# A graph convolution stage that reports its sums once per two groups

**Profiler page.** The page is one execution under the profiler, slowest core; times in us unless marked ns, Lnnn a source line. Parts: engine busy times, 40 slices in busy tenths (PEclk is TensorE's granted clock), DMA queues, the critical chain, the costliest instruction groups (busy, mean ns, idle before and its releaser), DMA issues. The chain is left out here.

```text
span 2563.8 us, 47112 instructions
## 1 busy us (share of the span) xinstructions
PE 2195.8 (86%) x12457; PEld 1818.3 (71%) x12458; DVE 1443.7 (56%) x4035; ACT 836.4 (33%) x2320; POOL 1613.0 (63%) x2085
## 2 busy tenths in 40 slices
PE   6968767778888866668799999999989999995998
PEld 5746655556665644448599999867769999994998
DVE  9865444436554644447622223289977888886111
ACT  2512222222222211116233333345544444441333
POOL 4767777777777777770265556377857777760333
PEclk9988899888887778685799999999989999996999
DMA  5233333333333333333143343232221111111222
GB/s 169 84 112 101 100 102 102 100 102 101 102 102 101 102 103 101 101 97 128 38 125 112 114 140 110 97 114 88 86 74 40 49 45 47 49 44 59 36 37 30
DMA packets 139023, 227.28 MB, mean 89 GB/s; under 512 B 26923, under 2 KB 99456, under 8 KB 138946
## 3 DMA queue, kind: packets, MB, share of 16 engines
q0 software_dynamic: 56240, 142.70, 20.0%
q1 hardware_dynamic: 81186, 82.10, 9.6%
q10 hardware_dynamic: 1520, 1.58, 0.2%
HBM read 174.97 MB, written 51.30 MB: 88 GB/s over the span
## 5 line engine op out<-in xcount | busy, mean ns | idle before, releaser
L945 POOL DMA_INDIRECT all_XN<-h_table,l_srcI x782 | 773.6, 989 | 243.7 <-issue 233.3
L1152 PE MATMUL gcn_acc<-all_XN,gcn_hot 128*128 128x256 f32 x796 | 255.5, 477 | 128.9 <-DMA all_XN<-h_table,l_srcI 115.0
L1152 PE MATMUL gcn_acc<-all_XN 128*128 128x256 f32 x768 | 244.1, 473 | 121.9 <-DMA all_XN<-h_table,l_srcI 105.0
L1152 PEld LDWEIGHTS gcn_acc<-all_XN,gcn_hot 128*128 128x128 f32 x796 | 178.2, 235 | 189.0 <-issue 110.1
L1152 PEld LDWEIGHTS gcn_acc<-all_XN 128*128 128x128 f32 x768 | 170.2, 232 | 178.0 <-issue 99.2
L1858 ACT ACTIVATE moe_hidden<-moe_hid_ps,moe_b 128x128 f32<-128x128 f32 x420 | 131.6, 364 | 277.5 <-PE moe_hid_ps L1939 277.5
L1045 DVE COPY_PREDICATED gcn_last_seen<-gcn_seen_sb,gcn_seen 128x392 f32<-128x392 int32 x98 | 57.7, 589 | 275.5 <-ACT gcn_seen_sb L879 275.4
L1939 PEld LDWEIGHTS moe_hid_ps<-moe_xst,held_held 128*128 128x128 f32 x1680 | 202.8, 192 | 10.6 <-issue 6.0
L879 ACT COPY gcn_seen_sb<-gcn_seen 128x392 f32<-128x392 f32 x98 | 47.6, 486 | 488.2 <-PE gcn_seen L1159 488.0
L1939 PE MATMUL moe_hid_ps<-moe_xst,held_held 128*128 128x128 f32 x1680 | 206.1, 276 | 0.6 <-DVE moe_xst L1879 0.6
L1946 PE MATMUL moe_y_ps<-held_held,moe_hidden 128*128 128x256 f32 x840 | 198.8, 380 | 0.3 <-DVE moe_y L1910 0.3
(11 more groups left out here) (440 smaller groups left out, 4592.0 us busy)
## 6 DMA issues: line engine op xcount, KB each, us to landing
held_held<-in_e_w SPq DMA_DIRECT2D x32, 512.0 KB
slots_out<-moe_y SPq DMA_DIRECT2D x105, 128.0 KB
all_XN<-h_table,l_srcI POOLq DMA_INDIRECT x782, 2.8
all_X<-in_x SPq DMA_DIRECT2D x7, 896.0 KB, 11.2
rows_table<-all_XN SPq DMA_DIRECT2D x7, 896.0 KB, 4.2
z_table<-held_held SPq DMA_DIRECT2D x49, 128.0 KB
x_table<-all_XN SPq DMA_DIRECT2D x49, 128.0 KB, 1.7
out<-all_X SPq DMA_DIRECT2D x49, 128.0 KB, 1.7
```

Of the source, the lines that this page charges most:

```text
L945: nc.gpsimd.indirect_dma_start(msg[b][:, c, :], None, self.h_table, bass.IndirectOffsetOnAxis(self.srcI[:, GE * g + c:GE * g + c + 1], 0)) ...
L1152: last = nc.tensor.matmul(acc[b % NA][:, :], hot[b % NH][:, c, :], msg[b][:, c, :], start=(c == 0), stop=(c == n - 1))
```

**Starting point.**

- time, median of 3: 2567.09 us (2565.68 to 2567.57)
- the profiled execution: 2565.55 us, span 2563.8 us, mean granted clock 0.907
- PE busy over the span: 2195.8 us (86%)
- DVE busy: 1443.7 us (56%)
- POOL busy: 1613.0 us (63%)
- 600 to 800 us: PE / DVE / POOL busy: 163.70 / 103.33 / 152.55 us
- 800 to 1000 us: PE / DVE / POOL busy: 142.60 / 101.88 / 152.76 us
- waits of POOL in 200 to 1150 us: 219.3 us on its own issue (720 times, longest 0.3), 4.6 us put down to PE's sums (15 times, longest 0.3)

**Task.**

```python
def _L0_gnn_ref(x, W, edge_index):
    N = x.shape[0]
    src, dst = (edge_index[0], edge_index[1])
    h = x @ W
    deg = jax.ops.segment_sum(jnp.ones_like(dst, dtype=h.dtype), dst, num_segments=N)
    deg_inv_sqrt = jnp.where(deg > 0, jax.lax.rsqrt(jnp.maximum(deg, 1)), 0.0)
    norm = deg_inv_sqrt[src] * deg_inv_sqrt[dst]
    msgs = h[src] * norm[:, None]
    out = jax.ops.segment_sum(msgs, dst, num_segments=N)
    return out
...
x = x + _L0_gnn_ref(xn, L0_gnn_W, edge_index) + _L0_mix_ref(xn[None], L0_mix_W_qkv, L0_mix_W_out, L0_mix_b_out)[0]
```

**Patch.** PE adds 2 to `summed` behind every odd group and nothing behind the even ones. POOL, DVE's one-hots, DVE's additions and PE's wait for a free bank each wait ahead of even groups only, for a value that covers the odd group behind it too. So POOL issues group g (even) once group g-3 is summed, PE sums group g (even) once group g-3 is added, and DVE adds group g (even) once group g+1 is summed. No arithmetic, transfer or buffer changes.

```diff
@@ POOL
                     for g in range(G):
                         b = g % NB
-                        after(pool, summed, g - NG + 1)
+                        if g % 2 == 0:
+                            after(pool, summed, g - NG + 2)
                         for c in range(edge_tiles(g)):
@@ DVE
                     def targets(g, b, q):
-                        after(dve, summed, g - NH + 1)
+                        if b % 2 == 0:
+                            after(dve, summed, g - NH + 2)
...
                     def add_up(g, b, q, seen_so_far=0):
-                        after(dve, summed, g + 1)
+                        if b % 2 == 0:
+                            after(dve, summed, g + 2)
                         after(dve, added, 2 * g)
@@ PE
                         after(pe, hot_ready, g + 1)
-                        after(pe, added, 2 * (g - NA + 1))
+                        if b % 2 == 0:
+                            after(pe, added, 2 * (g - NA + 2))
                         for c in range(n):
                             last = nc.tensor.matmul(acc[b % NA][:, :], hot[b % NH][:, c, :], msg[b][:, c, :], start=(c == 0), stop=(c == n - 1))
-                        last.then_inc(summed, 1)
+                        if b % 2 == 1:
+                            last.then_inc(summed, 2)
```

**Outcome.** Change in run time: +0.34%.

| | before | changed |
|---|---|---|
| time, median of 11 runs each | 2566.37 us (2564.42 to 2570.01) | 2575.50 us (2572.53 to 2578.94) |
| ratio, with 95% interval | | 1.0034 (1.0025 to 1.0043) |
| span of the profiled execution | 2563.8 us | 2573.7 us |
| last gather issued at | 1148.43 us | 1159.30 us |
| from there to the next stage's first table load | 7.64 us | 7.63 us |

The change costs 8.7 us (0.0034 x 2566.37). In the profiles the gather stage alone makes it: its last gather is issued 10.9 us later, and what follows takes as long as before. These are two single executions, so their 10.9 us need not be the 8.7 us of the medians.

A forecast was written before the change was run, and what follows sets the result against it. The prediction took the stage to be bound by POOL's issue of gathers. Its terms, 0 + 4.7 + 0.5 + 0.5 + 1.1 = 6.8 us, less a little, gave 6 us: 2573 us predicted, range 2566 to 2582.

The forecast's parts named there:

- fewer waits gain nothing: Whole gather stage: dropping half of POOL's waits gains 0, nor do PE's and DVE's fewer waits, since both have slack.
- Where POOL would stand: At the attention's preparation, ahead of group 84's first gather: POOL stands about 4.7 us, once, and cannot win it back.
- The catching up behind it: Behind POOL's stall at the attention's preparation: 0.5 us more.
- The deduction of 0.8 us for group 80's sums at the faster clock: At group 80's sums: "a little" taken off the 6.8 us sum, for their running at the faster clock.
- the strongest way to no slowdown: PE, resumed later, runs groups 80 and 81 at 1.99 us; stall under 2 us, time 2569; within 0.2% given 0.42.
- the similar restart near group 16: Near group 16: a restart like the one at the attention's preparation, costing 0.5 us.
- 1.1 us was put down to the end: End of the stage: group 194's additions wait for group 195's sums, the second pair follows, 1.1 us more.

**Why the prediction was right.**

**The main cause.** The gather stage runs at the pace of POOL's issue, and the change makes POOL stand for 7.48 us behind the attention's preparation (small products and copies between groups 79 and 80 that hold up PE's sums), at the first gathers of groups 84 and 86 (5.08 and 2.40 us beyond the usual gap). Letting POOL run two groups further ahead in the changed kernel took the cost from 0.34% to 0.04% of the time, 7.7 us of 8.7, while PE still waited 49.8 us for additions (50.3 in the changed kernel) and still ended group 81's sums 3.49 us after group 84's first gather was issued.

**That fewer waits gain nothing** was right. The gap ahead of a gather is 0.30 us with and without a wait, before and after, and no run with fewer waits was faster beyond its interval.

**Where POOL would stand** was forecast from two slacks at this place, and rightly. Before, group 84's gathers needed group 80's sums, which ended 1.8 us ahead of them; with the report behind odd groups they need group 81's, which ended 1.6 us late already. And group 80's sums must wait for the additions of group 77 and not of group 76. Those lie one DVE turn further on, behind the attention's addition, which itself waits for PE: the forecast had PE start 3.1 us later. In the changed kernel PE stands 2.65 us for these additions, ahead of group 80. Forecast stall 4.7 us, measured 5.08. That it came this close is in part luck: the forecast rests on one execution, in which group 79's sums took 3.67 us, and so did the changed kernel's profiled one. In a second profile of the kernel before they took 1.99 us, and group 80's sums ended 3.1 us ahead of group 84's gathers and not 1.8.

**The catching up behind it was the term that was mis-sized**: 0.5 us forecast without any working, 2.40 measured. In the kernel before, group 83's sums ended 1.5 us ahead of group 86's first gather (582.51 and 584.03), so there was a second slack to count. In the changed kernel PE waits again ahead of group 82, 2.64 us for group 79's additions, and the row shows the eight matmuls at 3.78 us; before, group 82's took 1.99 us with no wait. The granted clock was 0.50 from 585 to 590 us, against 1.00 from 575 to 580 us before. So PE ran slower just when it had to catch up. The deduction of 0.8 us for group 80's sums at the faster clock did not come either: they took 3.78 us as before. So the strongest way to no slowdown that the forecast named (groups 80 and 81 at 1.99 us behind the longer wait) did not come about: group 80's sums took 3.76 to 3.78 us and group 81's 1.99 us in all eight profiles, with and without the change.

**Two small terms were not there.** 0.5 us was put down to the similar restart near group 16: in the changed kernel POOL does not stand there at all. The kernel before had room there already: group 17's sums, which group 20's gathers now need, ended 0.84 us ahead of them (240.81 and 241.65). With the bank wait put back to per group POOL did stand there, for 0.98 and 1.43 us in two profiles; why stays open. And 1.1 us was put down to the end, where the last two groups' additions now come together. They do (four instructions, 1.89 us in one piece), but from the last gather to the next stage it is 7.63 us against 7.64: the last sums started 0.3 us sooner behind their gather, and the next stage followed the last addition after 1.1 us and not 1.8. What holds it there stays open.

**The sum** was 2573 us, 5.9 us above before; measured 2575.50, 9.1 us between the medians and 8.7 us by the ratio. The two misses in the stalls (+0.4 and +1.9 us), the two missing terms (-1.6 us) and the deduction that did not come (+0.8 us) leave about 1.3 us of it unexplained. That is within what the ratio's interval (6.4 to 11.0 us) leaves open. That the sum came within 3 us is luck in part: the 1.6 us that were not there stood in for most of the 1.9 us missed at the second stall. POOL's gathers were busy 3.2 us longer in the changed kernel's profile; that this is a cost of the change was not shown.

**By the medians the parts need each other.** With PE's bank wait alone made coarse the kernel was at 1.0011 (1.0001 to 1.0021), one stall of 2.69 us at group 86; with everything coarse but the bank wait at 0.9999 (0.9989 to 1.0008); with DVE's wait ahead of the additions alone at 0.9997. The likely reading is that the preparation, which holds PE up for about 10 us, uses up most of the slack, and that what is left bears one of the coarse waits but not both. The profiles bear this out only in part: with everything coarse but the bank wait POOL still stood, 4.79 us beyond its usual gaps in one execution and 1.96 us in another, and how often each comes was not measured.

**How deep the stall is goes with PE's clock** in the variant with the bank wait per group: in the execution with group 79's sums at 3.77 us POOL stood 4.41 us at group 84, in the one with 1.99 us 1.13 us. The Trainium skill, "TensorE: Matmul & The Clock Gate", section "HAM oscillation — how this bites in real kernels", describes a kernel whose matmuls come in bursts parted by waits for DMA of some 3 to 5 us, and in which every burst starts at the lower clock. The trace agrees in part, for waits that are shorter than those: in the changed kernel the sums of groups 80 and 82 take 3.78 us (the lower level, 1.2 GHz) behind waits of 2.65 and 2.64 us, those of 81 and 83, which follow other matmuls, 1.99 us. But group 80's sums took 3.78 us in the kernel before with no wait right ahead of them, and group 79's took 1.99 us in one execution and 3.77 us in another behind nearly the same wait (2.82 and 2.89 us), so the wait ahead does not settle it.

**What to carry to other kernels.**

A wait that is made coarser, or moved to every second step, shortens the slack ahead of it by up to a step, and costs time only where less than that is left; so look for the one place where the engines are furthest apart, here behind a chain that interrupts PE, and count the slack there in microseconds, for each wait and then for all of them together. If fewer waits are wanted, widen the window in the same edit: with POOL allowed two groups further ahead (it has 8 buffers and was allowed 4 groups ahead) the same coarse waits cost 0.04%, which is within the noise, and not 0.34%. They gained nothing either: the engine that sets the pace stands 0.30 us ahead of each gather with or without a wait.

**What the runs showed of the hardware.**

POOL's indirect gather takes 0.94 to 0.95 us in most cases and longer in about one of five (149 of 782 took over 1.0 us in the kernel before). Set against DVE's rows in the timeline of the kernel before, none of the 308 gathers that ran beside no DVE instruction took over 1.0 us; of the 237 beside a one-hot comparison of the targets (L1028, bf16 and f32 in, f32 out) 139 did, and these are 139 of the 149. Beside an addition (L1037) ran 292, of which 127 took longer, but every one of the 127 ran beside a comparison as well: of the 120 beside an addition and no such comparison none took over 1.0 us. In the changed kernel 277 gathers ran beside no DVE instruction, again without a long one, and 152 beside an addition and no comparison of the targets, without a long one either.

The Trainium skill, "GPSIMD Engine Reference", section "Specifications", says that GPSIMD's SBUF interfaces are shared with VectorE and that VectorE's instructions with two SBUF inputs contend for them. The one-hot comparison is such an instruction, and the trace agrees for it. It does not for another one with two SBUF inputs, the one-hot comparison of the sources (L1020, bf16 in and out): none of the 57 gathers beside it and no L1028 took over 1.0 us. What sets the two apart was not tested, nor did a run take L1028 away; the lengthening goes with it in the trace, and that is all that is shown.

The lengthening is small, on average 0.04 us per gather (989 against 945 ns), but over 782 gathers in a row it is some 34 us of the stage, an estimate from these two means.
